# Expert up weights staged in bf16 by GpSimd's queue; x loaded from ScalarE's queue

### What is the reference?

```python
xn = _layernorm(x, axis=-1)
# attention
qkv = jnp.einsum('bsh,oh->bso', xn, w_qkv) + b_qkv
q, k, v = jnp.split(qkv, 3, axis=-1)
probs = jax.nn.softmax(jnp.einsum('bqh,bkh->bqk', q, k) / sqrt(2048), axis=-1)
att = jnp.einsum('bso,po->bsp', jnp.einsum('bqk,bkh->bqh', probs, v), w_out) + b_out
# experts
ht = _rmsnorm(xn, rms_weight).reshape(-1, 2048)
w_dense = top2_normalised(softmax(ht @ router_w))           # tokens x 8
g = jnp.einsum('td,edf->tef', ht, w_gate)                   # w_gate, w_up: 8 x 2048 x 1024
u = jnp.einsum('td,edf->tef', ht, w_up)
eo = jnp.einsum('tef,efd->ted', silu(g) * u, w_down)        # w_down: 8 x 1024 x 2048
moe = jnp.einsum('te,ted->td', w_dense, eo)
sh = (silu(ht @ sw_gate) * (ht @ sw_up)) @ sw_down
out = x + att + moe + sh
```

### Which lines change?

A DRAM buffer `wu_d` holds the up weights of all eight experts in bf16. GpSimd's queue fills it in 32 pieces (expert, quarter): each is loaded with a cast into one of three SBUF buffers of 1 MB and stored from there. Nine pieces are issued at blocks 35 to 43, twelve at 49 to 60 (loads and stores alternate over two buffers), eleven at the shared tiles 0 to 10 (one buffer, load and store in turn). The routed stage then gathers the up chunks from `wu_d`, and expert 0's are plain loads from it; gate and down weights are gathered from fp32 as before. The first token loads of the shared stage wait for the stores out of the two buffers that they overlay. The loads of x are issued by ScalarE, two tiles ahead, and no longer by SyncE between its stores and transposes.

```diff
+    d_wu = scratch("wu_d", [NE * 512, 4096], BF16)
-    wu_rows = i_wu.rearrange("e (p h j) f -> (e p h) (j f)", p=128, h=4)
+    wu_pieces = i_wu.rearrange("e (p h j) f -> e h p (j f)", p=128, h=4)
+    wu_staged = d_wu.rearrange("(e p h) c -> e h p c", p=128, h=4)
...
+        wst = [at(f"wst{i}", o, [128, 4096], BF16) for i, o in enumerate((164, 172, 176))]
...
             # ScalarE
+            def x_load(t):
+                if t >= 2:
+                    sc.wait_ge(s_ht, t - 1)
+                sc.dma_start(out=xch[t % 2][:, :], in_=i_x[t * 128:(t + 1) * 128, :]).then_inc(s_x[t % 2], 16)
...
                               AF.Copy, scale=sr[t % 2][:, 1:2]).then_inc(s_ht, 1)
+                if t + 2 < NT:
+                    x_load(t + 2)
...
                 evac(b, 1)
+                if b in (1, 2):
+                    x_load(b - 1)
...
             # GpSimd
+            def piece_load(p, w, count):
+                if count > 0:
+                    gp.wait_ge(s_so[w], 16 * count)
+                gp.dma_start(out=wst[w][:, :], in_=wu_pieces[p // 4, p % 4, :, :]).then_inc(s_si[w], 16)
+
+            def piece_store(p, w, count):
+                gp.wait_ge(s_si[w], 16 * (count + 1))
+                gp.dma_start(out=wu_staged[p // 4, p % 4, :, :], in_=wst[w][:, :]).then_inc(s_so[w], 16)
...
+                if 35 <= b < 44 or 49 <= b < 61:
+                    p = b - 35 if b < 44 else b - 40
+                    if p == 0:
+                        gp.wait_ge(s_WO[3], 64)
+                    piece_load(p, p % 2, p // 2)
+                    if p > 0:
+                        piece_store(p - 1, (p - 1) % 2, (p - 1) // 2)
+                if b == 61:
+                    piece_store(20, 0, 10)
...
             def chunk(i, c):
-                if i == TS:
+                if i == TS and c < 4:
                     load_gu(c, i_wg[0, :, :], i_wu[0, :, :])
+                elif i == TS:
+                    if c == 4:
+                        gp.wait_ge(s_so[0], 16 * 11)
+                        gp.wait_ge(s_so[1], 16 * 10)
+                        gp.wait_ge(s_so[2], 16 * 11)
+                    gp.dma_start(out=gu[:, c * 4096:(c + 1) * 4096], in_=wu_staged[0, c - 4, :, :]
+                                 ).then_inc(s_ld[c], 16)
                 else:
                     k = c % 4 * NS + i - TS
-                    gp.indirect_dma_start(out=gu[:, c * 4096:(c + 1) * 4096], out_offset=None, in_=wg_rows if c < 4 else wu_rows,
+                    gp.indirect_dma_start(out=gu[:, c * 4096:(c + 1) * 4096], out_offset=None, in_=wg_rows if c < 4 else d_wu,
...
-            for i in range(1, 15):
-                gp.wait_ge(s_umm, 2 * i)
+            gp.wait_ge(s_st[0], st_need(63))
+            gp.wait_ge(s_so[1], 16 * 10)
+            for i in range(15):
+                if i > 0:
+                    gp.wait_ge(s_umm, 2 * i)
+                if i < 11:
+                    piece_load(21 + i, 2, i)
+                    piece_store(21 + i, 2, i)
                 if i == 11:
+                    gp.wait_ge(s_so[2], 16 * 11)
...
             # SyncE
             for t in range(NT):
-                if t < 2:
-                    sp.wait_ge(s_mm, 4 * (2 + t))
-                else:
-                    sp.wait_ge(s_xn, t - 1)
-                    sp.wait_ge(s_ht, t - 1)
-                sp.dma_start(out=xch[t % 2][:, :], in_=i_x[t * 128:(t + 1) * 128, :]).then_inc(s_x[t % 2], 16)
-                if t in (11, 12, 14):
-                    xn_group({11: 0, 12: 1, 14: 2}[t])
-                if t >= 1:
-                    ln_store(t - 1)
-            ln_store(15)
-            xn_group(3)
+                ln_store(t)
+                if t in (9, 10, 12, 15):
+                    xn_group({9: 0, 10: 1, 12: 2, 15: 3}[t])
...
+            sp.wait_ge(s_so[0], 16 * 11)
+            sp.wait_ge(s_so[1], 16 * 10)
             load_tok(0)
```

More of the change, by code:

```diff
@@ L109, in build_nc @@
         s_wr4 = [S(f"wout_in{i}") for i in range(4)]
+        s_si = [S(f"up_piece_in{i}") for i in range(3)]
+        s_so = [S(f"up_piece_out{i}") for i in range(3)]
         s_mm = S("block_mm")
```

### What did one profiled run look like?

The page is one execution under the profiler, slowest core; times in us unless marked ns, Lnnn a source line. Parts: engine busy times, 40 slices in busy tenths (PEclk is TensorE's granted clock), DMA queues, the critical chain, the costliest instruction groups (busy, mean ns, idle before and its releaser), DMA issues.

```text
span 2979.4 us, 33014 instructions; the slowest of 8 cores (2934.5 to 2979.4 us)
## 1 busy us (share of the span) xinstructions
PE 2650.3 (89%) x12891; PEld 1189.6 (40%) x12891; DVE 826.7 (28%) x1042; ACT 303.3 (10%) x346; POOL 619.4 (21%) x628
## 2 busy tenths in 40 slices
PE   5999789997999999997878686978788879999999
PEld 2454334443444444443423232423233334444444
DVE  0244300120012123331212121212121223444555
ACT  0244300100000010100000000000000000100000
POOL 1000000022000000001435353534353534111110
PEclk8999889998999999998979798978898989999999
DMA  9776868635862332238896969698968782977776
GB/s 131 151 195 156 208 110 151 120 67 55 163 142 64 72 79 84 67 103 151 164 169 139 169 140 170 148 171 176 179 137 174 151 164 82 335 224 247 235 209 213
DMA packets 396742, 451.58 MB, mean 152 GB/s; under 512 B 292640, under 2 KB 333744, under 8 KB 371248
## 3 DMA queue, kind: packets, MB, share of 16 engines
q0 software_dynamic: 108240, 209.48, 38.3%
q1 hardware_dynamic: 244096, 140.38, 20.6%
q10 hardware_dynamic: 44256, 99.63, 10.2%
HBM read 1205.72 MB, written 116.44 MB: 444 GB/s over the span
## 4 chain that ended last, share of the span: by engine, by line
PE 69%; DMA 23%; SPq 3%; issue 3%; POOL 2%; ACT 1%; DVE 0%; POOLq 0%; another core or an unknown queue 0%; DVEq 0%; ACTq 0%
PE psA L398 18%; PE psB L363 14%; PE psA L363 13%; DMA gu<-w_up,gidx 11%; PE psB L420 8%; PE psB L458 7%; PE psA L444 7%; DMA dn<-w_down,gidx 6%; SPq L1076 3%; DMA gu<-w_up 2%; DMA lu<-w_qkv 2%; DMA dn<-w_down 1%; POOL gu L988 1%; POOL dn L998 1%; PE psB L375 1%
## 5 line engine op out<-in xcount | busy, mean ns | idle before, releaser
L398 PE MATMUL psA<-gu,tokT 128*128 128x512 bf16 x3520 | 856.1, 403 | 176.9 <-DMA gu<-w_up,gidx 82.9
L398 PEld LDWEIGHTS psA<-gu,tokT 128*128 128x128 bf16 x3520 | 352.5, 102 | 645.8 <-issue 286.2
L706 DVE TENSOR_TENSOR hb<-sil,psA 128x512 bf16<-128x512 bf16 x110 | 258.8, 2539 | 933.6 <-PE psA L398 933.6
L420 PE MATMUL psB<-dn,hT 128*128 128x512 bf16 x1760 | 411.1, 392 | 51.6 <-DMA dn<-w_down,gidx 44.3
L420 PEld LDWEIGHTS psB<-dn,hT 128*128 128x128 bf16 x1760 | 174.8, 100 | 278.6 <-issue 85.2
L444 PE MATMUL psA<-xT,tokT 128*128 128x512 bf16 x1024 | 223.8, 379 | 0.0
L458 PE MATMUL psB<-vv,PT 128*128 128x512 bf16 x1024 | 223.5, 379 | 0.3 <-issue 0.3
L988 POOL DMA_INDIRECT gu<-w_up,gidx x152 | 150.1, 987 | 270.6 <-PE psA L398 257.2
L863 ACT ACTIVATE sil<-psA 128x512 bf16<-128x512 f32 x110 | 59.7, 595 | 1345.8 <-PE psA L398 1126.8
L998 POOL DMA_INDIRECT dn<-w_down,gidx x152 | 150.1, 988 | 205.0 <-PE psB L420 185.5
L988 POOL DMA_INDIRECT gu<-w_gate,gidx x152 | 150.2, 988 | 178.6 <-PE psA L398 131.3
(11 more groups left out here) (150 smaller groups left out, 1472.6 us busy)
## 6 DMA issues: line engine op xcount, KB each, us to landing
y_d<-yb ACTq DMA_DIRECT2D x78, 512.0 KB
xch<-x SPq DMA_DIRECT2D x16, 1024.0 KB, 8.3
ysh_d<-yb ACTq DMA_DIRECT2D x32, 512.0 KB
pre<-x SPq DMA_DIRECT2D x16, 1024.0 KB, 4.9
ysh<-ysh_d SPq DMA_DIRECT2D x16, 1024.0 KB, 9.0
out<-pre ACTq DMA_DIRECT2D x64, 256.0 KB, 9.3
lu<-w_qkv POOLq DMA_DIRECT2D x7, 2048.0 KB, 26.7
xn_d<-xnb SPq DMA_DIRECT2D x16, 512.0 KB, 4.3
```

Source lines behind the costliest of these rows:

```text
L398: last = te.matmul(bank(psA, 2 * part + n), tokT[i % 3][:, k * 128:(k + 1) * 128], gu[:, o:o + 512], start=(k == 0), stop=(k == 15))
L420: last = te.matmul(bank(psB, c), hT[i % 2][:, k * 128:(k + 1) * 128], dn[:, o:o + 512], start=(k == 0), stop=(k == 7))
L706: ve.tensor_mul(v3(hb[i % 2], 8)[:, :, n * 64:(n + 1) * 64].rearrange("p j q -> p q j"), sil[:, n * 512:(n + 1) * 512].rearrange("p (q j) ...
```

### What were the times without the change?

| | |
|---|---|
| time, median of 3 | 2977.33 us (2971.48 to 3014.18) |
| profiled execution, its own time | 2981.27 us |
| its span on the slowest core | 2979.4 us |
| TensorE busy | 2650.3 us, 89% |
| chain that ended last | PE 69%, DMA 23%, SPq 3%, issue 3%, POOL 2% |
| largest DMA steps of the chain | gu<-w_up,gidx 11%, dn<-w_down,gidx 6% |
| granted TensorE clock, 760 to 1036 us | 1.00 |
| granted TensorE clock, 1780 to 1930 us | 0.89 |
| share of DMA engines, 500 to 760 us | 0.53 |
| share of DMA engines, 760 to 1036 us | 0.50 |
| share of DMA engines, 1036 to 1330 us | 0.29 |
| share of DMA engines, 1780 to 1930 us | 0.83 |

### What was predicted before the run?

The prediction took TensorE in the routed stage to be bound by loads of a new expert's weights, on a serial queue. From 2977 us it took 105 and 10 off and added 15, giving 2877 us, range 2820 to 2935.

### Faster or slower?

Run time went down by 2.4%.

The changed kernel takes 2905.07 us (median of four, 2897.81 to 2908.19) where the kernel before takes 2977.33; the ratio is 0.9763, with a 95% interval of 0.9728 to 0.9798, so it is faster by 2.4%. The profiled execution's slowest core has a span of 2903.7 us (2979.4 before).

What follows compares the result with a forecast made beforehand.

Steps and rivals of the forecast that it cites:

- The main term: Routed stage: bf16 up chunks land sooner, saving 10 to 16 us for each of eight experts, 80 to 125, taken as 105.
- The cost: Third product and V': pieces nearly fill the engines and loads stand behind them on Pool's queue, 15 us of new TensorE waits.
- The 10 us for moving the loads of x: Moving x loads off SP's queue frees them of the transposes, taking 10 of TensorE's 32.2 us wait for xT.
- The other side: Third product and V': pieces saturate the queue, TensorE stalls some 10 us in most blocks, near 3040 us; slower, chance 0.06.
- The forecast of 100 us: Whole kernel: 2977 - 105 - 10 + 15, about 2877 us; chance 0.80 for faster by over 2%.

### Why was the prediction right, and which of its terms were off?

**What made the kernel faster is the source of the up chunks.** In the routed stage each new expert brings 4.19 MB (as bf16) of up chunks, cast on the way from fp32, which stand behind the gate chunks on GpSimd's queue and end last of the two. Read from a bf16 copy, the last up chunk lands 35 us after its issue instead of 48 (means of seven gathers on the slowest core of each kernel), TensorE's wait for gathered up chunks falls from 82.9 to 26.1 us, and the routed stage from 1156.4 to 1029.7 us. With all of the staging kept and only the up chunks put back to fp32, the stage was at 1154.8 us again and the kernel took 1.027 of the kernel before, where the changed kernel takes 0.9763.

**The main term, 105 us for eight experts, held.** The prediction took 10 to 16 us for each expert from the two queues' rates (184 GB/s with casts, 328 GB/s without) and the down quarters' time. The step from the last up chunk's issue to its landing measured 13.2 us less for each expert, 105.8 us in all. The routed stage gained 126.7 us because the down quarters' step also shortened, by 12.8 us in all, and 8 us lie between these steps. The engine time agrees in kind: in the routed stage the casting queue moved the same bytes (116.76 and 116.53 MB) in 59.6% of 1140 us before and in 56.2% of 1010 us after, 112 us less for the 33.6 MB that are no longer cast. That is about 3.3 us for each MB, where the rates had given 2.4.

**TensorE's clock, which the prediction did not name, rose with it and gave a small part.** The stage's 126.7 us are 81.1 us less idle time and 45.6 us less busy time for the same matmuls: the granted clock of the stage rose from 0.88 to 0.93, that is, fewer matmuls ran at 1.2 GHz. But 37.5 of the 45.6 us lie in stretches that end with a landing, in which TensorE also stood idle (221 us before, 140 after); there the landing sets the end, and a quicker matmul would only have waited longer. What the clock gave on the chain is the stretch between the last up chunk's landing and the issue of the down quarters: eight of these took 90.6 us before, seven of them at a clock of 0.76 to 0.86, and 77.3 after, all at 1.00, so about 13 us. Sizing the gain by the landing of the last chunk was right; sizing it by the waits alone would have given 81 us. The Trainium skill, "TensorE: Matmul & The Clock Gate", section "HAM oscillation — how this bites in real kernels", tells of matmuls that run at the lower clock after a wait for a DMA; this trace agrees, with 0.88 at 223 us of idle time and 0.93 at 142.

**The cost was right in kind and too small: 15 us were counted, 36 are shown.** A piece is one quarter of an expert's up weights, 1 MB in bf16, loaded and stored by GpSimd's queue; twelve of the 32 run in the stage that makes V' (blocks 48 to 63). The term that was mis-sized is what they cost there. The prediction gave a piece 6 us of cast and 3 of store, found that one for each block of 13.8 us "nearly fills the engines", and counted stalls from weights that stand behind pieces. By volume it was close: the engines' share in V' went from 0.51 to 0.91, which over 279 us is 9.3 us for each of the twelve. It did not count that pieces stand behind weights, nor what waits for the last piece. (Its reading that the staging falls into slices 2 to 6 tenths busy left out one at 8, from 745 to 819 us, at the end of the third product.) Nine of the twelve kept pace with the blocks (13.5 us on average); three stood behind two chunks of shared weights and took 36.1, 24.2 and 24.1 us. So pieces that began on time at 841.6 us ended at 1066.4 us, 18 us after V' did. The first tokens of the shared stage go into the same SBUF as the pieces, so their load, 22.4 us with full engines, came after that: TensorE waited 41.2 us there on the slowest core, where it had waited 5.4 before, and up to 62.7 on others. The wait on the slowest core thus sat not in the blocks, where the prediction looked, but at the one place where the buffers change hands.

With the twelve pieces left out of V' (their places filled by second stores in the shared stage) the wait was gone on all cores and the kernel took 0.9642 of the kernel before, against 0.9763: about 36 us. Exchanging store and load in the issue order, so that no store stood behind the next piece's load, left the wait at 28 to 62 us and the time at 0.9823 (0.9755 to 0.9890), so the load in front of the store was not its cause; more than one piece's load in flight at a time was not tried, nor other SBUF for the pieces. What sets a piece's 12 to 15 us, the engines' rate or the memory behind them, was not taken apart.

**Another 12 us stood between the two slowest cores before V', and are not shown to be the change's.** Up to block 40 they are 0.9 us apart (663.8 and 664.7 us). Block 40 then takes 38 us before and 47 after, with gaps between its matmuls for which the profile shows no cause. Three cores of one die show this in the kernel before (38 to 46 us), and three of a die with only the loads of x moved (43 to 49 us), where no piece runs; on the other die the block takes 14 us. On the four cores of the changed kernel that do not show it, TensorE waited 23 to 25 us for value weights at block 44, where it had been 7 to 13: about the 15 us that the prediction counted for late weights, but on cores that then waited 53 to 63 us more for the first tokens and were not the slowest. With the pieces of both the third product (blocks 32 to 47) and V' left out, that wait was 4 to 10 us on one die, and 19 to 27 on the same die with those of V' alone left out; the shared stage began some 19 us earlier there, but the cores ended at the same time. Whether the third product's pieces cost anything at the end stays open.

**The 10 us for moving the loads of x did not come.** The prediction held that SyncE's transposes kept back the loads of x. The move alone took 1.0007 (0.9944 to 1.0069) of the kernel before, and TensorE's wait for the transposed layer norm before block 21 was 25 to 29 us where it had been 28 to 34, made up in part by waits at earlier blocks. In the chain before, that stretch is a line of SyncE's transposes, stores of the normalised tokens and activations, and a load of x is one step of 7.8 us in it; with the loads moved that step is gone and the line of transposes stays. The Trainium skill, "DMA: Bandwidth & Descriptors", section "Issuing engines are not separate DMA queues", says that another issuing engine saves only the time of the sequencer that issues; the trace agrees within its noise, with no time saved that can be seen.

**The other side.** The strongest way to a slower kernel, stalls of 10 us in most blocks through late weights, did not happen: on the slowest core TensorE was busy for all of the 279 us from block 44 to the end of V'. The net was the routed stage's 126.7 us, less 47.9 us ahead of it and 2.8 us at the end, 76.0 us on the trace. The forecast of 100 us was high by the cost that it had under-counted (36 us with the end) and the gain of the x loads that it had counted (10 us), and low by 22 us in the routed stage; that these errors partly cancel is luck.

### What carries over to other kernels?

Where a stage waits for weights that arrive as fp32 and are cast on the way, a bf16 copy made earlier is worth what the last chunk's landing moves. That is more than the waits show (118.6 us of landings against 81 us of idle time here), since the engine also works, in part at the lower clock, while the chunks land. Price the staging by the stretch in which it runs: add its engine time to what is already in flight, and look at what stands ahead of each piece on its queue. Then look for where its buffers are next used, since that hand-over is where a late staging was paid here, in one piece.

### What did the hardware show that was not expected?

In the routed stage the engines' time for a MB that is cast exceeded that for a plain one by about 3.3 us (112 us for 33.6 MB), more than the 2.4 us that the two queues' mean rates give. Of the 45.6 us by which the stage's matmuls became shorter at the higher clock, only about 13 lay where they limited. And with the engines full, a transposing load of 0.5 MB of tokens took 22.4 us from issue to landing.
